# Rewriting the preparation of a fused attention and expert kernel: two buffer sets, half of PSUM, early maxima, throw-away matmuls

**Trace summary.** The page is one execution under the profiler, slowest core; times in us unless marked ns, Lnnn a source line. Parts: engine busy times, 40 slices in busy tenths (PEclk is TensorE's granted clock), DMA queues, the critical chain, the costliest instruction groups (busy, mean ns, idle before and its releaser), DMA issues.

```text
span 817.9 us, 19208 instructions
## 1 busy us (share of the span) xinstructions
PE 704.2 (86%) x5654; PEld 418.5 (51%) x5654; DVE 577.7 (71%) x977; ACT 448.5 (55%) x1089; POOL 258.5 (32%) x305
## 2 busy tenths in 40 slices
PE   2887337689799999999789999899999999989897
PEld 1455323334344445444334435499999983534344
DVE  5454289688577788788577788666666667999434
ACT  3722010266466676666556676667666655657541
POOL 3344240266557512111102112100000006767731
PEclk9988555599989999999989999999999998999689
DMA  8045968315653263134032133022222225111724
GB/s 232 32 135 136 194 145 245 59 48 92 242 93 70 63 169 58 17 63 57 14 58 39 26 61 52 16 61 68 70 67 67 68 70 78 45 46 47 176 74 138
DMA packets 60743, 71.40 MB, mean 87 GB/s; under 512 B 9790, under 2 KB 47902, under 8 KB 60474
## 3 DMA queue, kind: packets, MB, share of 16 engines
q1 hardware_dynamic: 56588, 62.18, 33.5%
q0 software_dynamic: 4096, 8.40, 3.8%
HBM read 41.11 MB, written 26.67 MB: 83 GB/s over the span
## 4 chain that ended last, share of the span: by engine, by line
PE 56%; DVE 6%; ACT 6%; DMA 2%; issue 2%; POOL 1%; SPq 0%; ACTq 0%; DVEq 0%; POOLq 0%
PE bank L1142 16%; PE bank L1157 15%; PE bank L1199 8%; PE bank L1217 8%; ACT probs L702 6%; PE bank L1118 5%; DVE mx L864 4%; PE bank L1125 2%; DMA k_high<-slots_out_d,slot 1%; DMA stack<-mrow 1%; PE bank L1208 1%; PE bank L1240 1%; PE bank L1254 1%; POOL k_high L591 1%; DVE xn_all L932 1%
## 5 line engine op out<-in xcount | busy, mean ns | idle before, releaser
L702 ACT ACTIVATE probs<-bank 128x512 f32<-128x512 f32 (+3 forms) x768 | 318.6, 493 | 238.6 <-PE bank L1142 235.8
L864 DVE TENSOR_REDUCE mx<-bank 128x2 f32<-128x1024 f32 (+3 forms) x320 | 344.4, 1114 | 81.1 <-PE bank L1125 68.8
L1142 PE MATMUL bank<-stack 64*128 64x512 f32 (+3 forms) x768 | 240.7, 443 | 40.5 <-ACT probs L702 21.3
L1142 PEld LDWEIGHTS bank<-stack 64*128 64x128 f32 x768 | 109.7, 193 | 221.7 <-ACT probs L702 159.0
L608 POOL TENSOR_SCALAR_AFFINE_SELECT probs<-probs 128x512 f32<-128x512 f32 x128 | 81.6, 639 | 440.6 <-ACT probs L702 440.2
L1118 PE MATMUL bank<-stack 64*128 64x512 f32 (+3 forms) x768 | 178.9, 405 | 6.1 <-DVE mx L864 5.9
L1157 PE MATMUL bank<-probs,vst 128*32 128x512 f32 (+3 forms) x1536 | 171.2, 519 | 1.8 <-POOL probs L608 1.6
L1118 PEld LDWEIGHTS bank<-stack 64*128 64x128 f32 x768 | 89.1, 201 | 14.0 <-DVE mx L864 13.2
L1199 PE MATMUL bank<-tiles_s,staged 128*128 128x128 f32 x576 | 77.9, 278 | 0.8 <-ACT tiles_s L707 0.8
L1125 PE MATMUL bank<-masks_b 64*128 64x128 bf16 (+1 forms) x1024 | 77.9, 219 | 0.0
L1217 PE MATMUL bank<-staged,q_high 128*128 128x128 f32 x576 | 76.2, 275 | 0.5 <-DVE k_high L965 0.5
(11 more groups left out here) (116 smaller groups left out, 434.6 us busy)
## 6 DMA issues: line engine op xcount, KB each, us to landing
stack<-parts_d SPq DMA_DIRECT2D x96, 128.0 KB
slots_in_d<-probs SPq DMA_DIRECT2D x1, 4608.0 KB, 20.5
tiles_s<-slots_in_d SPq DMA_DIRECT2D x72, 64.0 KB, 1.8
slots_out_d<-k_high SPq DMA_DIRECT2D x72, 64.0 KB, 1.5
early<-in_w_experts SPq DMA_DIRECT2D x1, 4112.0 KB
parts_d<-early SPq DMA_DIRECT2D x8, 512.0 KB, 5.1
stack<-parts_d SPq DMA_DIRECT2D x64, 64.0 KB
heads_d<-xnT SPq DMA_DIRECT2D x124, 18.0 KB
```

The costliest lines, as they stand in the source:

```text
L702: nc.scalar.activation(probs[n % 3][:, h, q0:HALF], st_of(at)[:, 0:HALF - q0], ACT.Exp, scale=SCALE).then_inc(s["probs_made"], 1)
L864: v.tensor_reduce(to, src.rearrange("p g (a k) -> p g a k", k=w), AX_X, ALU.max, negate=True).then_inc(s["scores_read"], 1)
L1142: mm(st_of(at)[:, 0:HALF - q0], kstk[r][g][:, hp, kb * P:(kb + 1) * P], qstk[r][g][:, hp, c * HALF + q0:(c + 1) * HALF], start=True, stop=True
```

**Timings so far.**

- three runs: 819.13, 820.54, 821.37 us, median 820.54
- the profiled execution: 819.88 us, of which the span is 817.9
- mean granted clock of PE: 0.914 of full
- busy: PE 704.2 us (86%), DVE 577.7 (71%), ACT 448.5 (55%), POOL 258.5 (32%)
- preparation to the first scores: 150.7 us

**Reference program.**

```python
xn = layernorm(x)                          # x is (4, 1024, 128)
q, k, v = (xn @ W.T for W in (Wq, Wk, Wv)) # 16 heads of 8
q, k = rope(q), rope(k)                    # q*cos + rotate_half(q)*sin
attn = softmax(causal(q @ k.T / sqrt(8)))
probs = softmax(xn @ router_w.T)           # 8 experts, the top 2 taken, shares normalised
ffn = sum(share * (relu(xn @ w1.T + b1) @ w2.T + b2))
out = x + (attn @ v) @ Wo.T + ffn
```

**Change tried.**

- The turned rows, the rotated q and k, their sums, high parts and low parts have two buffers each, used by even and odd sequences. The second set lies in `probs` and `tiles_s`, which are free until unit 0. Loops over sequences are written out.
- `normalise` writes into `xn_all` directly, and `keep_rows` is gone. DVE's order mixes `row_stats` and `normalise` of later sequences between the four rotations of sequence 0 and 1.
- The sequences use PSUM pairs 0 and 1 alone. The order on PE is logits, q, swapped q, k, swapped k, values, and the transposes of the next sequence.
- Pairs 2 and 3 are thus free for score items: nine of the 20 of unit 0 stand between the steps of sequences 2 and 3 (`PREPARED`), and DVE reads them there. Item 0 waits for the stack of unit 0.
- SP stores each part as soon as it is made, loads the stack of unit b after the parts of sequence b, and zeroes the slots in four DMAs. The rows of ones and zeros come from `mrow`.
- ACT clears a stack per sequence; POOL does both additions of a sequence before the two subtractions.
- `keep_warm` issues matmuls of ones by ones (bf16, 512 columns) whose results nobody reads: 28 at the start, 30 before the counting, one after each remaining item, 6 before the turn of the maxima and 16 before the first scores.

```diff
-        tq, tk, qr, kr = (early[:, NT * C + i * S:NT * C + (i + 1) * S] for i in range(4))
...
+        xnTs = [xnT[:], tiles_s[:].rearrange("p t c -> p (t c)")]
...
+        spare = [t[:].rearrange("p h q -> p (h q)") for t in probs]
...
+        turned_q, turned_k, rope_q, rope_k = (
+            [early[:, NT * C + i * S:NT * C + (i + 1) * S], spare[i // 2][:, i % 2 * S:(i % 2 + 1) * S]]
+            for i in range(4))
+        high_q, high_k = [q_high[:], spare[2][:, 0:S]], [k_high[:, 0:S], spare[2][:, S:2 * S]]
...
+        PREPARED = {(2, "k"): 1, (2, "ks"): 1, (2, "v"): 1, (3, "logits"): 1, (3, "q"): 1, (3, "qs"): 1, (3, "k"): 1,
+                    (3, "ks"): 1, (3, "v"): 1}
...
+        WARM = [28, 30, 1, 6, 16]
...
+                for first, n, part, tile in (("q_first", 0, 0, high_q[b % 2]), ("k_first", 1, 0, high_k[b % 2]),
+                                             ("q_split", 0, 1, rope_q[b % 2]), ("k_split", 1, 1, rope_k[b % 2])):
+                    sp.wait_ge(s[first], b + 1)
+                    sp.dma_start(parts_d[n, b * G:(b + 1) * G, :, part, :, :].rearrange("g h d s -> (g h) d s"), tile
+                                 ).then_inc(parts_written[n][b % 2], 16)
...
+                sp.wait_ge(s["stack_cleared"], i + 1)
+                for g in range(2):
+                    sp.dma_start(kstk[i][g][KROWS:KALL, :, :].bitcast(F32).rearrange("n h (t q) -> n (h t) q", q=P), one_rows
+                                 ).then_inc(stack_loaded[i], 16)
...
+                tiles = slice(i * TILES // 4, (i + 1) * TILES // 4)
+                sp.dma_start(slots_in_d.rearrange("(j p) c -> p j c", p=P)[:, tiles, :],
+                             zeros.unsqueeze(1).broadcast_to([P, TILES // 4, C])).then_inc(s["slots_zeroed"], 16)
...
-            keep_rows(0)
+            sp.wait_ge(s["rows_ready"], 1)
+            sp.dma_start(zero_rows_d.rearrange("n (t q) -> n t q", q=P), zero_rows).then_inc(s["zeros_stored"], 16)
             for b in range(B):
-                if more_sequences(b):
-                    keep_rows(b + 1)
                 keep_parts(b)
+                if b == 0:
+                    for written in parts_written:
+                        sp.wait_ge(written[0], 16 * PARTS)
+                if b == 0:
                     sp.wait_ge(s["zeros_stored"], 16)
+                if b < 3:
+                    load_ones(b)
+                    load_stacks(b, b)
+                if b == 0:
+                    sp.wait_ge(s["zeros_ready"], 1)
+                zero_slots(b)
+            load_ones(3)
             for written in parts_written:
-                sp.wait_ge(written, 16 * PARTS * B)
+                for i in range(2):
+                    sp.wait_ge(written[i], 16 * PARTS * 2)
...
-            pool.wait_ge(s["zeros_ready"], 1)
+            pool.memset(ones_b[:], 1.0).then_inc(s["ones_ready"], 1)
...
+                for first, r, high, split_done in (("q_first", rope_q[i], high_q[i], "q_split"),
+                                                   ("k_first", rope_k[i], high_k[i], "k_split")):
+                    pool.wait_ge(s["roped"], 2 * b + 2)
                     pool.wait_ge(s[first], b + 1)
                     pool.tensor_tensor(r.bitcast(F32R), r, high, ALU.subtract).then_inc(s[split_done], 1)
...
+            pool.wait_ge(s["const_loaded"], 16)
+            k.done(pool.tensor_copy(before_b[:], const_s[:, P:2 * P]))
+            k.settle()
+            pool.memset(zeros, 0.0).then_inc(s["zeros_ready"], 1)
+            pool.wait_ge(s["masks_loaded"], 16)
+            k.done(pool.tensor_copy(masks_b[:], masks_s))
+            k.settle()
+            pool.sem_inc(s["consts_ready"], 1)
+            for b in range(B):
                 split(b)
...
+            roots(0)
+            roots(1)
+            turned(0)
+            keep_logits(0)
+            roots(2)
             act.wait_ge(s["zeros_ready"], 1)
             clear_stack(0)
+            for b in range(B):
+                high(b, 0)
+                keep_values(b)
+                if b + 1 < B:
+                    turned(b + 1)
+                if b == 0:
+                    roots(3)
+                    nc.scalar.activation(table_s[:, 1:2], eps_s[:], ACT.Exp).then_inc(s["table_loaded"], 1)
+                high(b, 1)
+                if b + 1 < B:
+                    keep_logits(b + 1)
+                    clear_stack(b + 1)
+            act.wait_ge(s["rt_shifted"], 1)
+            nc.scalar.activation(rt[1], rt[0], ACT.Exp).then_inc(s["rt_exped"], 1)
...
-            act.wait_ge(s["slots_zeroed"], 16)
+            for written in parts_written:
+                act.wait_ge(written[1], 16 * PARTS * 2)
...
+                for t in range(b * T, (b + 1) * T):
+                    last = v.tensor_scalar(xn_all[:, t, :], x_all[:, t, :], mean_var[:, t, 0:1], rstd[:, t:t + 1],
+                                           ALU.subtract, ALU.mult)
...
+                if b >= 2:
+                    dve.wait_ge(s["roped"], 2 * (b - 2) + n)
+                v.tensor_tensor(t[b % 2], ps, cos_s, ALU.mult).then_inc(s[used], 1)
...
+                if b >= 2:
+                    dve.wait_ge(written[b % 2], 16 * PARTS)
+                v.tensor_tensor(r[b % 2], ps, sin_s, ALU.mult).then_inc(s[used], 1)
...
             row_stats(0)
             normalise(0)
             row_stats(1)
+            normalise(1)
+            dve.wait_ge(s["tab_loaded"], 16 * 2)
+            cos_q(0)
             row_stats(2)
+            sin_q(0)
+            normalise(2)
+            cos_k(0)
             row_stats(3)
+            sin_k(0)
+            for b in range(1, B):
+                early_items(b, "logits")
+                cos_q(b)
+                early_items(b, "q")
+                sin_q(b)
+                early_items(b, "qs")
+                if b == 1:
+                    normalise(3)
+                cos_k(b)
+                early_items(b, "k")
+                sin_k(b)
+                early_items(b, "ks")
+                early_items(b, "v")
...
+                if isinstance(u, int) and u == 1:
+                    for i in range(4):
+                        dve.wait_ge(stack_loaded[i], 32 + 12 * 16)
...
-            for n in range(NI):
+            for n in range(sum(PREPARED.values()), NI):
...
+            def keep_warm(n, to):
+                for _ in range(n):
+                    mm(bank[:, to, :], ones_b[:], ones_b[:].unsqueeze(1).broadcast_to([P, CK, P]), start=True, stop=True)
...
+                    last = nc.tensor.transpose(pair[0][:, t * P:(t + 1) * P], xn_all[:, b * T + t, :], ident)
...
+            def early_items(b, stage):
+                for n in items_at(b, stage):
+                    if n == 0:
+                        pe.wait_ge(stack_loaded[0], stack_count(0, 0))
+                        pe.wait_ge(s["consts_ready"], 1)
+                    score_item(0, 0, n)
+            def sequence(b):
                 pe.wait_ge(s["xnT_ready"], b + 1)
...
+                    last = mm(pair[0][:, t * E:(t + 1) * E], xnTs[b % 2][:, t * P:(t + 1) * P], w_router[:],
                               start=True, stop=True)
                 last.then_inc(s["logits_made"], 1)
+                early_items(b, "logits")
+                if b:
+                    pe.wait_ge(s["v_copied"], b)
+                project_rows(b, 0, 1, "q_made")
+                early_items(b, "q")
+                pe.wait_ge(s["logits_copied"], b + 1)
+                project_rows(b, 1, 0, "qs_made")
+                early_items(b, "qs")
                 pe.wait_ge(s["q_used"], b + 1)
+                project_rows(b, 2, 1, "k_made")
+                early_items(b, "k")
+                pe.wait_ge(s["qs_used"], b + 1)
+                project_rows(b, 3, 0, "ks_made")
+                early_items(b, "ks")
+                pe.wait_ge(s["k_used"], b + 1)
                 for t in range(T):
-                    last = mm(pair[1][:, t * C:(t + 1) * C], xnT[:, t * P:(t + 1) * P], w_proj[:, 4, :],
+                    last = mm(pair[1][:, t * C:(t + 1) * C], xnTs[b % 2][:, t * P:(t + 1) * P], w_proj[:, 4, :],
                               start=True, stop=True)
                 last.then_inc(s["v_made"], 1)
+                early_items(b, "v")
+                if b + 1 < B:
+                    turn_rows(b + 1)
+            def count_tokens():
...
+            pe.wait_ge(s["ones_ready"], 1)
+            keep_warm(WARM[0], 0)
+            pe.wait_ge(s["const_loaded"], 16)
+            pe.wait_ge(s["w_loaded"], 16 * 2)
+            turn_rows(0)
+            for b in range(B):
+                sequence(b)
             pe.wait_ge(s["v_copied"], B)
+            keep_warm(WARM[1], 3)
+            count_tokens()
+            for n in range(sum(PREPARED.values()), NI):
                 score_item(0, 0, n)
+                keep_warm(WARM[2], 3)
+            keep_warm(WARM[3], 3)
             turn_max(0, 0)
             pe.wait_ge(stack_loaded[1], stack_count(1, 1))
```

(62 more changed lines are left out.)

196 lines of the change are left out of this document (54 added, 142 removed).

**Predicted.** It took single buffers, with DVE waiting 21.1 us on stores, to bound sequences 1 to 3. First scores 28.8 us earlier plus 2.2 at the first unit's start gave 31.0 off 819.88, about 789; range 781 to 799.

**After the run.** The kernel now needs 2.4% less time.

The changed kernel takes 800.91 us (median of four, 799.87 to 802.58); the kernel before took 820.68 beside it. The ratio is 0.976 with a 95% interval of 0.974 to 0.979: 2.4% faster. The forecast was 789 with a range of 781 to 799, so the side was right, the size too large by 12 us, and the range missed.

The account below looks back on a forecast made before the run.

Parts of the forecast that it names:

- I take half of 3.6 for three sequences, about 5: Sequences: router, values and transposes cost some 3.6 us more per sequence at half clock; half charged, about 5 us.
- as now: Sequences: ground for halving the clock charge; the order keeps small matmuls next to the turn copy's idle, as before.
- the layout: Sequences: instructions laid out in each engine's program order; periods 16.6, 14.4, 16.1 us, routing may start at 80.6 before clock cost.
- the sum: Whole kernel: first scores 28.8 us earlier plus 2.2 at the first unit's start, 31.0 us off, about 789.
- up to 1.2 in all: Eleven remaining maxima reads: extra time from one throw-away matmul per item if PE is at half clock.
- forecast 2.2: Start of the first unit: 2.2 us gained from a faster clock, halfway between 0 and 4.3.
- A second set of buffers works on the real bound: Sequences 1 to 3: single buffers end the waits; DVE waits 21.1 us for stores of the previous sequence's parts.
- The clock full (782): Rival: PE's clock stays full through sequences, maxima and first unit's start; 782 us, chance 15%.
- The transfers as the bound (797: Rival: the transfer queue falls behind in the sequences, delaying a stack, sines or maxima's rows by 8 us; 797 us, chance 20%.
- Half clock throughout (824): Rival: PE at half clock throughout, routing at 111.7 and first scores 4 us late; 824 us, chance 5%.
- the likeliest case: The forecast itself, about 789 us, with its own range 785 to 794; chance 60%.
- the third rival: PE at half clock throughout the sequences, costing about 31 us there; 824 us, chance 5%.

Follow-up runs that it names:

- the filled kernel: Changed kernel plus throw-away matmuls in PE's waits of sequences 0 to 2, and more before the counting and first scores; 786.30 us, ratio 0.958.
- the kernel with the new order: Changed kernel with DVE's statistics and normalisations moved behind the rotations in sequences 0 and 1, no added throw-away matmuls; 789.24 us, ratio 0.959.

**Why the prediction had the stages right and the price of the clock wrong.**

**The failed step** is one term, "I take half of 3.6 for three sequences, about 5". The half clock of the sequences cost 13.3 us in the profile of the result. Against the filled kernel the first sequence lost 3.2 and the second 6.7. The third and fourth lost 4 half passes of 0.43 each, 1.7 twice (in the rows at 62.43 and 80.07), in the filled kernel too. In the changed kernel's second profile routing starts 3.4 us earlier, and the same reckoning gives 9.9, still about twice the term. The term counted only router, values and transposes, the instructions seen slow in the earlier trace rows; measured, the projections pay as well, 2.5 us in the second sequence, and 1.7 in those where the clock seemed full. It charged nothing to the first sequence, which lost 3.2. Its halving had no ground in a row but "as now". It was not as now: the new order of DVE puts a normalisation that POOL stretches to 4.2 us in front of a rotation for which PE waits, 3.55 us in the first sequence and 3.38 in the second. In this profile the clock fell in the second of these waits (0.50 from 53 on), and within 2 us behind the first. The forecast laid that order out instruction by instruction and took from it DVE's time alone, not PE's idle time and its clock. The Trainium skill, TensorE: Matmul & The Clock Gate, section "HAM oscillation — how this bites in real kernels", describes a PE that waits for transfers between bursts and is throttled anew in each wait. The trace agrees that it happens anew in every sequence, here with waits for DVE and ACT and not for transfers. The forecast gave that course 5%, and only as "throughout"; a price between its 5 and its 31 had no rival of its own.

**The other terms of the sum.** With the clock's cost taken out, the sequences end at 34.3 + 16.4 + 15.1 + 16.0 = 81.8, against 80.6 from the layout: the periods of 16.6, 14.4 and 16.1 were right within 0.7, and the start within 0.8. Routing 14.1 against 13.9: the four two-input instructions of the sum took 0.42 each, and two earlier ones of the chain, at 95.49 and 98.68, met POOL's last subtractions, with 1.86 and 1.17. That is 2.2 us too much where the sum gave back 1.6. Eleven reads 14.2 against 12.4: "up to 1.2 in all" was named for half clock and left out of the sum, and it was 1.6 and more. Slots 10.4 against 10.0. So of the 12.0 us by which the first scores (133.9) came later than forecast (121.9), 8.3 are the clock in the sequences, 1.2 the layout, 0.2 routing, 1.8 the reads and 0.4 the slots. The stretch behind the first scores gave 1.8 of the forecast 2.2, but not where it was forecast: from the first scores to the product at 144.32 (161.95 before) it is 10.45 us in place of 11.21, so the start of the first unit gave 0.8, at a granted clock of 0.62. The other 1.0 lies in later stages, whose length varies by more than that from profile to profile, and is luck. The 28 throw-away matmuls at the start delayed nothing, as said: they end at 9.3, and the transposes start at 9.77 when the rows are there. The filled kernel, whose sequences still lose 3.4 us to the clock against the 5 charged, comes close to the forecast: first scores at 121.15 (121.9), time 786.3 (789).

**Which part works.** "A second set of buffers works on the real bound" was wrong in its weight. The wait on the stores was the bound, but with the wait put back 5.6 of its 21.1 us return, so most of it was removed by something else in the change. The new order and the earlier stores are the candidates, which no run separates. The second buffers of the parts are worth 1 to 4 us of first scores, and nothing that the medians show. The early items give 4 to 7 us of first scores, as a stage bounded by DVE (twenty reads) is spread over stages in which DVE idles.

**The rivals.** The clock full (782): not this kernel, but the filled one comes within 5 us of it. The transfers as the bound (797, the nearest number): it did not happen. The DMA share was 0.97 and 0.89 and no compute engine waited for a transfer between 35 and 134 us; PE reached item 0 at 69.45 and found its stack. Its time was near, its reason wrong. Half clock throughout (824): the right mechanism, with 10 to 13 us in the sequences in place of 31 and 7.

**The range.** It was made from the rivals' times, and the likeliest case's own range (785 to 794) let the clock cost 10 at most, where its bounds were 0 and 31. Two us more would have held the result; the reason to give them was there, in the third rival at a part of its price.

**What to carry to other kernels.**

Where TensorE waits between short bursts, price the clock for every matmul from the wait to the recovery, big ones included, and look at the start-to-start spacing: a window's mean of 0.90 hides 1.7 us. Throw-away matmuls helped in the very waits in which the clock fell (12 us here); the change's own, elsewhere, brought nothing that the medians show, and the one between items took 1.6 us because it made PE the bound. Cheaper still is to ask what the other engine does while TensorE waits and move what isn't needed behind what is: that alone gave 6 to 10 us of first scores, and a ratio of 0.959 against 0.976.

**What the runs showed of the hardware that was not expected.**

- The clock fell behind a wait of only 1.1 us and sixteen 8-column matmuls, with PE at work for 15.7 of 16.8 us, and did so in both profiles of the changed kernel and in the filled one, which had four throw-away matmuls ahead of that router and a wait of only 0.28 us behind them (all read 0.90 in the third and fourth sequences). So the wait alone does not account for it.
- How much of a sequence runs at half clock changes from one execution to the next of the same program: 23.1 and 19.3 us for one sequence. The Trainium skill, TensorE: Matmul & The Clock Gate, section "What's actually happening", says that the number of slow matmuls varies between runs of one kernel with the phase in which it starts. The two profiles agree that it varies; no run here shows the cause.
- Normalisations slow down beside POOL: alone one takes 2.14 us, with one addition of 2.35 us beside it 4.22, with two subtractions of 2.4 us 6.39, and with an addition and two subtractions, 7.0 us of POOL's time, 8.45. The last two, from DVE's timeline of the kernel with the new order:

```profile
32.29 6.39 DVE L791 TENSOR_SCALAR xn_all<-early,staged 128x128 f32<-128x128 f32 x8
...
46.68 8.45 DVE L791 TENSOR_SCALAR xn_all<-early,staged 128x128 f32<-128x128 f32 x8
```
